# An early-fusion block: the queries and keys of two image pairs made over five images, the last expert stage in steps of one expert, and one normalization scaled later

### What does this kernel compute?

```python
h = tokens(x, txt)                                    # (8, 192, 64)
h = h + L0_attn(_layernorm(h), ...)
h = h + L0_ffn(_layernorm(h), ...)                    # softmax attention with RoPE, then a gated mixture of 8 experts
h = h + L1_attn(_layernorm(h), Wt, Wx, bh, Wa, ba)
h = h + L1_ffn(_layernorm(h), Wr, br, W1, b1, W2, b2, gamma, beta)

def _L1_attn_ref(inputs, Wt, Wx, bh, Wa, ba):
    q = jnp.einsum('bld,du->blu', inputs, Wt)         # UNITS = 32
    k = jnp.einsum('bld,ud->blu', inputs, Wx)
    beta = jnp.tanh(q[:, :, None, :] + k[:, None, :, :] + bh)
    alpha = jnp.einsum('bqku,u->bqk', beta, Wa[:, 0]) + ba[0]
    a = jax.nn.softmax(alpha, axis=-1)
    return jnp.einsum('bqk,bkd->bqd', a, inputs)

def _L1_ffn_ref(x, Wr, br, W1, b1, W2, b2, gamma, beta):
    routing_weights = jax.nn.softmax(jnp.mean(x, axis=1) @ Wr + br, axis=-1)   # one row per image
    expected_loads = routing_weights.sum(axis=0) * (N / B)
    scale = jnp.where(expected_loads > capacity, capacity / expected_loads, 1.0)
    routing_weights = jax.nn.softmax(routing_weights * scale, axis=-1)
    ...  # the two largest of 8 experts, their weights by softmax: w_dense
    h = jax.nn.gelu(jnp.einsum('nd,edf->enf', xf, W1) + b1[:, None, :], approximate=False)
    y = jnp.einsum('enf,efd->end', h, W2) + b2[:, None, :]
    out = jnp.einsum('ne,end->nd', w_dense, y).reshape(B, S, D)
    return _layer_norm(out + x, gamma, beta)
```

### Which lines change?

Three things change together. The scaling of Z moves behind the maxima of all eight images. In the tanh stage the transposes, keys and queries of pairs 2 and 3 are placed in images 0 to 4, one step in an image, and VectorE's seven key steps of a pair are split over two images; the inputs of the last stage for pairs 0 to 2 are normalized in images 5 and 6, from a centred copy in Y. In the last stage `hidden` makes one expert for one pair, `step(n)` the second pair of expert n - 1 and the first of expert n, over three pairs of PSUM banks; the first transposes of pair 3 come after nine of them. All eight images' second matrices are scaled on VectorE (before: six there, two on GpSimd), and GpSimd adds beta in two parts. The filler matmuls (`keep_busy`) go from 12 to 16.

```diff
@@ -40,6 +40,7 @@
 EARLY = 7
 POOLED = 6
 FT = (3, 4, 5, 6)
+EAGER = 8
 QK = (5, 0)
 XB = (0, 1, 3, 3)
@@ -331,17 +332,20 @@
             for m in range(POOLED):
                 pool.wait_ge(S["u3"], m + 1)
                 nc.gpsimd.tensor_tensor(BW0[:, m, :], silu[:, m % 2, :], bw[:, m % 2, :], ALU.mult).then_inc(S["bw"], 1)
-            for name in ("z3", "z4"):
-                for g in range(PAIRS):
-                    inv_root(name, g, rstd)
+            for g in range(PAIRS):
+                inv_root("z3", g, rstd)
+            for g in range(PAIRS - 1):
+                inv_root("z4", g, rstd)
+            def with_beta(t, n):
+                nc.gpsimd.tensor_tensor(H[:, t, :], H[:, t, :], c("beta")[0:P].unsqueeze(1).to_broadcast([P, n, D]),
+                                        ALU.add).then_inc(S["hb"], 1)
+
+            pool.wait_ge(S["z5"], PAIRS - 1)
+            with_beta(slice(0, NT - 4), NT - 4)
+            inv_root("z4", PAIRS - 1, rstd)
             pool.wait_ge(S["z5"], PAIRS)
-            nc.gpsimd.tensor_tensor(H[:, :, :], H[:, :, :], c("beta")[0:P].unsqueeze(1).to_broadcast([P, NT, D]),
-                                    ALU.add).then_inc(S["hb"], 1)
-            pool.wait_ge(S["hb"], 1)
-            pool.wait_ge(S["wbc"], 1)
-            for b in range(B - 2, B):
-                nc.gpsimd.tensor_tensor(W2S[:, b, :, :], c("e2").rearrange("p (e d) -> p e d", e=NE),
-                                        bc(wBC[:, b, :], D), ALU.mult).then_inc(S["w2p"], 1)
+            with_beta(slice(NT - 4, NT), 4)
+            pool.wait_ge(S["hb"], 2)
 
             def last_sum(g):
                 t = slice(4 * g, 4 * g + 4)
@@ -499,10 +503,10 @@
                     after(act, "al_mm", b * RND // 2 + r // 2 - 1)
                     nc.scalar.activation(TH[:, r % 4, :, :], ps[:, 3 * (r % 2):3 * (r % 2) + 3, 0:CW],
                                          ACT.Tanh).then_inc(S["tanh"], 1)
-                    if (b, r) in ((0, 3), (1, 1)):
-                        attention_rows(b + 2)
-                    if (b, r) in ((0, 5), (1, 3)):
-                        biased_keys(b + 2)
+                    if (b, r) in ((0, 5), (2, 5)):
+                        attention_rows(2 + b // 2)
+                    if (b, r) in ((1, 1), (3, 5)):
+                        biased_keys(2 + b // 2)
                     if r == 3 and b > 0:
                         softmax_exp(b - 1)
 
@@ -518,14 +522,14 @@
             last_features(1)
             last_features(2)
 
-            def gelus(c0, experts):
-                for e in experts:
-                    n = c0 * NE + e
-                    act.wait_ge(S["e1_mm"], n // 2 + 1)
+            def gelus(numbers):
+                for n in numbers:
+                    c0, e = n // NE, n % NE
+                    act.wait_ge(S["e1_mm"], n + 1)
                     nc.scalar.activation(G1[:, 2 * c0:2 * c0 + 2, e, :], ps[:, 2 * (n % 3):2 * (n % 3) + 2, 0:CW], ACT.Gelu,
                                          bias=c("b1")[:, e:e + 1]).then_inc(S["gelu"], 1)
 
-            gelus(0, range(NE))
+            gelus(range(EAGER))
             last_features(PAIRS - 1)
             act.wait_ge(S["rl_max"], 1)
             nc.scalar.activation(rt[:, 1, :], rt[:, 0, :], ACT.Exp, accum_out=rs[:, 1:2]).then_inc(S["rl_exp"], 1)
@@ -542,9 +546,9 @@
                 nc.scalar.activation(oT[:, g % 2, :], bank(6 + g % 2, 128, N), ACT.Identity, bias=b2rows[:, g:g + 1]
                                      ).then_inc(S["oT"], 1)
 
-            gelus(1, range(6))
+            gelus(range(EAGER, 2 * NE - 2))
             token_rows(0)
-            gelus(1, range(6, NE))
+            gelus(range(2 * NE - 2, 2 * NE))
             for g in range(1, PAIRS):
                 token_rows(g)
 
@@ -716,9 +720,8 @@
                 bk = 4 - 4 * (b % 2)
                 V_.tensor_reduce(head_columns(b, 0), ps[0:P, bk:bk + NH, 0:P], axis=X, op=ALU.max)
                 V_.tensor_reduce(head_columns(b, 1), ps[0:P, bk:bk + NH, P:3 * P], axis=X, op=ALU.max).then_inc(S["nmax"], 1)
-                if b == 1:
-                    dve.wait_ge(S["rstd"], ROOT["z2"] + 1)
-                    V_.tensor_tensor(Z[:, :, :], Z[:, :, :], bc(rstd[:, :], D), ALU.mult).then_inc(S["z2"], 1)
+            dve.wait_ge(S["rstd"], ROOT["z2"] + 1)
+            V_.tensor_tensor(Z[:, :, :], Z[:, :, :], bc(rstd[:, :], D), ALU.mult).then_inc(S["z2"], 1)
 
 
             def mean_square(g):
@@ -929,7 +932,6 @@
 
             norm(H, Z, "z3", (PAIRS - 1,))
             keys(1)
-            attention_queries(2)
             def shift_rows(b):
 
                 dve.wait_ge(S["al_mm"], (b + 1) * RND // 2)
@@ -976,34 +978,38 @@
                 seen(stats(H, g))
                 seen(moments(g))
                 variance(g)
+                t = slice(4 * g, 4 * g + 4)
+                n_centred[g] = marked(V_.tensor_tensor(Y[:, t, :], H[:, t, :], bc(mv[:, t, 0], D), ALU.subtract))
 
             def ffn_input(g):
 
                 dve.wait_ge(S["rstd"], ROOT["z4"] + g + 1)
-                for t in range(4 * g, 4 * g + 4):
-                    last = V_.tensor_scalar(XR[:, t, :, :], H[:, t, :].unsqueeze(1).to_broadcast([P, 2, D]), mv[:, t, 0:1],
-                                            rstd[:, t:t + 1], ALU.subtract, ALU.mult)
-                last.then_inc(S["z4"], 1)
-                standard(H, Z, rstd, g).then_inc(S["z5"], 1)
+                t = slice(4 * g, 4 * g + 4)
+                seen(n_centred[g])
+                V_.tensor_tensor(XR[:, t, :, :], Y[:, t, :].unsqueeze(2).to_broadcast([P, 4, 2, D]),
+                                 bc(rstd[:, t], D).unsqueeze(2).to_broadcast([P, 4, 2, D]), ALU.mult).then_inc(S["z4"], 1)
+                V_.tensor_tensor(Z[:, t, :], Y[:, t, :], bc(rstd[:, t], D), ALU.mult).then_inc(S["z5"], 1)
 
             for b in range(B):
                 shift_rows(b)
                 if b:
                     add_context(b - 1)
-                if b and b % 2 == 0:
-                    ffn_moments(b // 2 - 1)
-                if b == 0:
-                    keys(2)
+                if b in (0, 3):
+                    attention_queries(2 + b // 3)
                 divide_rows(b)
-                if b == 0:
-                    attention_queries(3)
-                if b and b % 2 == 0:
-                    ffn_input(b // 2 - 1)
+                for c0, part in ((), ((2, 0), (2, 1), (2, 2), (2, 3)), ((2, 4), (2, 5), (2, 6)), ((3, 0), (3, 1), (3, 2)),
+                                 ((3, 3), (3, 4), (3, 5), (3, 6)), (), (), ())[b]:
+                    key_part(c0, part)
+                if b in (2, 5, 6):
+                    ffn_moments((0, 1, 2)[(2, 5, 6).index(b)])
+                if b == 5:
+                    ffn_input(0)
+                if b == 6:
+                    ffn_input(1)
+                    ffn_input(2)
                 if b == B - 1:
                     feature_sums(0)
                 key_rows(b)
-                if b == 0:
-                    keys(3)
             feature_sums(1)
             add_context(B - 1)
             ffn_moments(PAIRS - 1)
@@ -1070,7 +1076,7 @@
             seen(n_products)
             V_.tensor_reduce(b2rows[0:D, :], wb2[0:D, 0:B:2, :], axis=X, op=ALU.add)
             V_.tensor_reduce(b2rows[D:128, :], wb2[D:128, 1:B:2, :], axis=X, op=ALU.add).then_inc(S["b2"], 1)
-            for b in range(2, B - 2):
+            for b in range(2, B):
                 scale_weights(b)
             dve.wait_ge(S["z5"], PAIRS)
 
@@ -1091,7 +1097,7 @@
                     last = V_.scalar_tensor_tensor(Y[:, t, :], Y[:, t, :], mv[:, t, 0:1], c("gamma")[0:P],
                                                    ALU.subtract, ALU.mult)
                 last.then_inc(S["y_mean"], 1)
-            dve.wait_ge(S["hb"], 1)
+            dve.wait_ge(S["hb"], 2)
             dve.wait_ge(S["y_mean"], PAIRS)
             dve.wait_ge(S["rstd"], ROOT["y"] + PAIRS)
             for t in range(NT - 4, NT):
@@ -1499,27 +1505,35 @@
                         contract(b, r - 2)
                     elif later:
                         contract(b - 1, RND - 2)
-                    if (b, r) in ((0, 2), (1, 0)):
-                        if b == 0:
-                            pe.wait_ge(S["h2"], PAIRS)
-                        else:
-                            pe.wait_ge(S["qp"], 3)
-                        attention_input(b + 2)
-                    if (b, r) in ((0, 4), (1, 2)):
-                        attention_keys(b + 2)
-                    if (b, r) in ((0, 6), (1, 4)):
-                        attention_products(b + 2)
+                    if (b, r) == (0, 2):
+                        pe.wait_ge(S["h2"], PAIRS)
+                        attention_input(2)
+                    if (b, r) == (2, 2):
+                        pe.wait_ge(S["h3"], 1)
+                        attention_input(3)
+                    if (b, r) == (0, 6):
+                        attention_keys(2)
```

(78 more changed lines are left out.)

### Where does the old version spend its time?

One profiled execution on the slowest core, in us unless ns is written; L12 is line 12 of the kernel. 1 busy time (PEld: TensorE's weight loads), 2 busy tenths in 40 slices (PEclk: granted clock), 3 DMA queues, 4 the chain that ended last, 5 costly groups with the idle time before them and its releaser, 6 DMA issues.

```text
span 331.5 us, 6990 instructions
## 1 busy us (share of the span) xinstructions
PE 281.8 (85%) x2844; PEld 159.0 (48%) x2844; DVE 205.1 (62%) x644; ACT 151.7 (46%) x233; POOL 71.1 (21%) x83
## 2 busy tenths in 40 slices
PE   0579899898999889989898699879999999749891
PEld 0138656667866334334333245445555655423560
DVE  0068887734786856776877854573537446736666
ACT  1014110024533832233242178868988887665410
POOL 8637273003342700010000110000101001120245
PEclk9999999659999999999999969999999999997996
DMA  7999500000000000000100101100000000000001
GB/s 217 330 280 247 124 2 0 2 2 2 6 2 1 2 0 0 2 0 1 20 0 2 18 2 13 18 9 2 2 2 3 2 0 3 2 0 0 2 13 36
DMA packets 10435, 11.33 MB, mean 34 GB/s; under 512 B 8170, under 2 KB 8429, under 8 KB 10147
## 3 DMA queue, kind: packets, MB, share of 16 engines
q1 hardware_dynamic: 9168, 8.06, 9.9%
q10 hardware_dynamic: 803, 2.38, 2.1%
q0 software_dynamic: 432, 0.45, 0.8%
HBM read 10.65 MB, written 0.69 MB: 34 GB/s over the span
## 4 chain that ended last, share of the span: by engine, by line
PE 60%; DVE 17%; ACT 12%; issue 6%; DMA 3%; POOL 1%; ACTq 1%; POOLq 0%; DVEq 0%
PE ps L226 55%; ACT SP_ L500 6%; DMA xP<-in_patches_dram 3%; DVE up_sb L896 2%; DVE up_sb L901 2%; PE ps L1475 1%; DVE stat L576 1%; ACT LQ_ L525 1%; ACT SP_ L434 1%; ACT mT L494 1%; DVE yrec L745 1%; DVE mx L718 1%; PE ps L1242 1%; DVE mv L582 1%; DVE SP_ L1063 1%
## 5 line engine op out<-in xcount | busy, mean ns | idle before, releaser
L500 ACT ACTIVATE SP_<-ps 128x1152 f32<-128x1152 f32 x64 | 68.7, 1129 | 13.0 <-PE ps L226 12.9
L300 POOL TENSOR_TENSOR rstd<-rstd,mhalf 96x4 f32<-96x4 f32 (+1 forms) x17 | 19.7, 1161 | 185.1 <-DVE rstd L587 184.9
L226 PE MATMUL ps<-TA,w 64*128 64x384 f32 (+1 forms) x240 | 53.1, 533 | 6.9 <-ACT LQ_ L525 2.6
L449 ACT ACTIVATE up_sb<-ps 128x384 f32<-128x384 f32 (+1 forms) x44 | 21.5, 491 | 49.1 <-PE ps L226 48.3
L226 PE MATMUL ps<-SP_,c 128*32 128x192 f32 x768 | 38.8, 336 | 3.0 <-ACT SP_ L500 1.8
L226 PE MATMUL ps<-RH,LQ_ 102*128 102x384 bf16 x192 | 39.7, 338 | 1.7 <-ACT SP_ L500 1.3
L226 PEld LDWEIGHTS ps<-SP_,c 128*32 128x32 f32 x768 | 22.9, 111 | 17.4 <-issue 11.3
L226 PEld LDWEIGHTS ps<-TA,w 64*128 64x128 f32 (+1 forms) x240 | 18.8, 183 | 24.8 <-issue 7.1
L226 PE MATMUL ps<-up_sb,c 128*64 128x192 f32 (+1 forms) x176 | 24.0, 352 | 2.1 <-DVE up_sb L901 2.0
L226 PEld LDWEIGHTS ps<-RH,LQ_ 102*128 102x128 bf16 x192 | 16.8, 101 | 18.7 <-ACT SP_ L500 8.8
L901 DVE TENSOR_TENSOR up_sb<-up_sb,ps 128x384 f32<-128x384 f32 (+1 forms) x33 | 18.3, 554 | 10.9 <-PE ps L226 5.6
(11 more groups left out here) (240 smaller groups left out, 459.4 us busy)
## 6 DMA issues: line engine op xcount, KB each, us to landing
LQ_<-in_rep_dram SPq DMA_DIRECT2D x8, 576.0 KB, 19.4
w<-in_w_dram ACTq DMA_DIRECT2D x1, 1345.5 KB, 12.0
c<-in_c_dram SPq DMA_DIRECT2D x1, 1181.0 KB, 16.1
xP<-in_patches_dram SPq DMA_DIRECT2D x3, 256.0 KB, 4.1
xP<-in_patches_dram ACTq DMA_DIRECT2D x3, 256.0 KB, 8.2
out_dram<-Y SPq DMA_DIRECT2D x8, 48.0 KB, 1.6
sel<-in_sel_dram POOLq DMA_DIRECT2D x1, 352.0 KB, 7.3
qrows<-qp SPq DMA_DIRECT2D x8, 36.0 KB, 1.9
```

The source lines that it names most:

```text
L226: return nc.tensor.matmul(out_, lhsT, rhs, start=start, stop=stop, **k)
L300: nc.gpsimd.tensor_tensor(part, part, mhalf[:, 0:tiles], ALU.pow).then_inc(S["rstd"], 1)
L449: nc.scalar.activation(silu[0:rows, m % 2, :], ps[0:rows, 3 * (m % 2), 0:CW], ACT.Silu).then_inc(S["silu"], 1)
L500: nc.scalar.activation(TH[:, r % 4, :, :], ps[:, 3 * (r % 2):3 * (r % 2) + 3, 0:CW], ACT.Tanh).then_inc(S["tanh"], 1)
```

### How long did it take before?

| | before |
|---|---|
| median of 2 runs | 335.87 us (335.05 to 336.69) |
| the profiled execution, its own time | 333.27 us |
| its span in the trace | 331.5 us |
| TensorE matmul busy | 281.8 us (85%) |
| VectorE busy | 205.1 us (62%) |
| ScalarE busy | 151.7 us (46%) |
| GpSimd busy | 71.1 us (21%) |
| chain that ended last | TensorE 60%, VectorE 17%, ScalarE 12%, issue 6%, DMA 3% |

### What happened to the run time?

Change in run time: -3.1%.

| | before | after |
|---|---|---|
| median | 333.99 us (329.89 to 336.69, 10 executions) | 321.26 us (320.77 to 325.76, 11 executions) |
| ratio after / before | | 0.969, 95% interval 0.9637 to 0.9742 |
| the profiled execution, its own time | 333.27 us | 323.68 us |
| its span | 331.5 us | 321.9 us |
| mean granted clock of TensorE, share of 2.4 GHz | 0.956 | 0.975 |

The kernel became faster. The medians (12.7 us apart) are of all executions; the ratio leaves out those over 1.5% above their kernel's fastest, which are many for the kernel before (one series of 25 of its executions ran from 329.37 to 338.25 us), so it shows less than the medians do.

A forecast was written before the change was run, and what follows sets the result against it. The prediction took a chain that changes engine as the bound and priced each part where it acts: 1.1 + 1.5 + 1.1 + 4.2 = 7.9 us off 335.87, giving 328.0 us, range 324.5 to 332.0.

The forecast's parts named there:

- the price of the clock at the scores: Score matmuls after TensorE's wait: whether the clock stays up without the gap is open; 1.5 us counted as gain.
- 1.1 us for the wait: Score maxima: scaling all Z behind the eighth maximum, where VectorE is idle, returns 1.1 us.
- The 7.9 us: Whole kernel: predicted total gain, 1.1 + 1.5 for the scores, 1.1 for the tanh stage, 4.2 for the last stage.
- the jam of VectorE work: Tanh stage: pair 3's key steps delay image 1's maximum by 1.7 us while TensorE stands 1.79 us; this goes.
- work lost from image 1 that had filled waits: Tanh stage: less filler work in image 1 gives some of the gain back, leaving 1.1 us net.
- Eight Gelus ending earlier: Last stage: single experts over three bank pairs take about 0.9 us each, so eight end some 3 us earlier.
- the denser VectorE work ahead: Before the last image: denser VectorE work takes back 0.5 us of the last stage's gain.
- The start of the mixture behind the weights: Last stage: without GpSimd's concurrent 2.48 us of weight scaling, the first mixture starts about 1.5 us sooner after the weights.
- The longer hidden sequence: Last stage: a longer sequence of hidden products takes back 0.6 us.
- The way from the router to the weights: Last stage: the broadcast of the weights comes 0.8 us earlier.
- The strongest way to the other side: Last 45 us: single-expert steps leave TensorE small gaps, its clock falls, time ends near 339 us; slower overall: chance 0.04.

### Why was the prediction right on the direction and wrong on the size?

The forecast was 328.0 us, with a range of 324.5 to 332.0; the median is 321.26 us. The direction and the gain of over 2% were right, the range missed by 3.2 us.

**The main cause of the result, and of what it has beyond the forecast,** is one VectorE instruction that was moved: the scaling of Z (1.21 us) stood between two score maxima and made TensorE wait 1.23 us, and in the wait or one image behind it TensorE's granted clock fell from 2.4 to 1.2 GHz, where it stayed for some 10 to 14 us. With the instruction moved, the way from the first maximum to the first exponential fell from 19.71 to 13.91 us. That is the largest of the three gains in the profiled executions (5.80 us, beside 5.11 in the last stage and 2.45 in the tanh stage). By the medians of kernels with one part alone it is no larger than the last stage's: the moved instruction alone brought the kernel from 334.0 to 329.26 us, the last stage alone to 328.97, the tanh stage alone to 331.69. Undone in the changed kernel, the move cost 4.9 us (326.14 in place of 321.26 us), and with the wait kept but filled with matmuls that kernel took 322.70 us.

**The step that failed: the price of the clock at the scores.** The forecast called the clock open and counted 1.5 us, a mean of nothing and some 3 us, beside 1.1 us for the wait. With the wait filled by matmuls the stretch took 14.86 us: so of the 5.80 us 0.95 were the wait's and 4.85 the clock's. The rows of the kernel before and of the changed one show where these lay:

```profile
67.92 2.79 PE L1242 MATMUL ps<-eyes,mx 96*128 96x96 f32 x16
...
64.82 1.81 PE L1248 MATMUL ps<-eyes,mx 96*128 96x96 f32 x16
```

The four later images cost 2.03 us each at the low clock and 1.42 us at the high one (2.4 us), these transposes of the maxima 1.0 us more, and the fillers and first products behind them the rest. In three other profiled executions with the wait the clock fell one image later, and the fall was worth 3.35 us (18.21 us for the stretch). The sum should have had 0.95 + 4.85 = 5.8 us where it had 2.6.

How often the clock falls there is less certain. In the four profiled executions with the wait it fell, in the four without it or with it filled it did not. But 12 of 32 timed executions of the kernel before took 329.4 to 331.2 us at a mean clock of 0.970 to 0.980, the others 333.1 to 338.3 us at 0.947 to 0.961, and one of the four with the move undone took 322.58 us at 0.986. Being spared this fall would fit these, but none of them has a trace. So the size of the fall was mis-priced for certain, while its chance stays open: the traces say more than one in two, the timed executions leave room for a third without it.

**The starting point.** The 7.9 us were taken off 335.87 us, a median of two executions. Ten gave 333.99 us. That is 1.9 us of the 6.7 us between forecast and median; the other 4.8 us are the gain's. The forecast also held everything outside the changed places at its time; in the profiled execution of the changed kernel the clock fell in the mixture, which took 3.45 us more.

**The tanh stage: mechanism right, size too small.** The forecast had 1.1 us: 1.7 us for the jam of VectorE work that held up image 1's maximum, less 0.6 us for work lost from image 1 that had filled waits, as the matmuls only move. With this part alone the stage took 87.76 us against 89.59 to 90.29 us untouched. From the transposes of image 0's attention rows to the last maximum nothing changed at all, 66.08 and 66.07 us: by the starts of these transposes the image with the jam took 12.05 us and now takes 10.74, and the next two take 11.10 and 11.09 in place of 10.44 each, so the removed jam (1.61 us, near the forecast's 1.7) pays exactly for the three steps that arrived there (0.30 + 0.66 + 0.65 us, though their matmuls take 0.52, 0.89 and 0.86 us). The whole gain lies ahead of that, where images 0 and 1 lost the same three steps: 21.69 us with this part alone, 23.59 us with the last stage's alone, 1.9 us less. So the move itself freed 1.9 us and cost 1.6, a gain of 0.3 us where the forecast had a loss of 0.6; with the jam that makes 1.9 us. The other 0.5 us of the 2.45 between the two profiled executions is most likely the clock, which was low at the stage's start in both, and longer in the kernel before (its first 24 products with Wa took 2.15 us there and 1.92 us in the changed kernel; high, they take 1.18); no run isolates it.

**The last stage: each term near, the clock again missing.** Eight Gelus ending earlier, less the denser VectorE work ahead, was forecast as 3.0 - 0.5 = 2.5 us and measured 2.72. The start of the mixture behind the weights was forecast as 1.5 us and measured 1.70 (3.45 to 1.75): with no scaling on GpSimd beside it, VectorE's small product of 128 by 64 took 0.22 us in place of 1.06, and the second scaling 0.68 in place of 1.54. The Trainium skill, in SBUF — State Buffer, section "SBUF: two separate sides", says that a VectorE operation with two inputs from SBUF and one of GpSimd that reads SBUF lock each other out for a whole instruction; the trace of before fits that, with VectorE 0.84 and 0.86 us longer beside two GpSimd scalings of 1.24 us each:

```profile
306.85 1.06 DVE L1067 TENSOR_TENSOR wb<-wBC,c 128x64 f32<-128x64 f32 x1
...
298.34 0.22 DVE L1073 TENSOR_TENSOR wb<-wBC,c 128x64 f32<-128x64 f32 x1
```

The first of these rows is of the kernel before, the second of the changed one. The longer hidden sequence was forecast as 0.6 us lost and measured 0.63.

The way from the router to the weights was forecast as 0.8 us and gave 1.32 us where the clock stayed high. VectorE's routing chain took 7.55 us in both kernels, from the router's product to the end of this:

```profile
303.93 0.21 DVE L1056 TENSOR_TENSOR Vall<-rt,eyes 8x64 f32<-8x64 f32 x1
305.51 0.43 PE L226 MATMUL ps<-Vall,ones 8*128 8x64 f32 x2
...
296.74 0.21 DVE L1062 TENSOR_TENSOR Vall<-rt,eyes 8x64 f32<-8x64 f32 x1
297.01 0.43 PE L227 MATMUL ps<-Vall,ones 8*128 8x64 f32 x2
```

In the kernel before (first pair) the product with the weights started 1.37 us after its input was done, as TensorE was late with the work ahead of it: eight hidden products that began at 304.02 us, behind twelve fillers that took 3.60 us, part of them at the low clock. In the changed kernel (second pair) it started at once, behind sixteen fillers of 3.63 us and four hidden products. An estimate from the rows: the eight products had only to wait for a Gelu that ended near 303.1 us, so at most some 0.9 of the 1.37 us are the clock's, and the rest is the finer order's; no run parts the two. With the last stage's edit alone this way was 0.8 us longer than before (10.20 against 9.39 us), as sixteen fillers ahead of the weights' product took 5.79 us at the low clock and 3.63 us at the high one. The forecast priced them at the high clock only.

**What did not come about.** The strongest way to the other side was that many small waits of the one-expert steps lower the clock in the last 45 us and end near 339 us. In the changed kernel the clock of that stretch was lower only at its very end, and six of eight Gelus ran back to back (5.03 us). But the low clock did come, at the router's small products, in two of the four profiled executions with the new last stage (with the last stage alone, and in the changed kernel with the fillers at the scores), and cost 2.1 and 2.3 us. It is not the one-expert steps that bring it: the kernel with the tanh part alone, which has the old last stage, took 10.28 us there too, against 9.26 to 9.39 us in the others with the old one.

The Trainium skill, in TensorE: Matmul & The Clock Gate, section "What's actually happening", says that the low clock is the default and that activity lifts it, with no level between the two. The traces agree: matmuls in the idle time kept the fall at the scores away, and an image's score matmuls take either 0.75 or 1.29 us.

### What carries over to other kernels?

A wait of TensorE of about one microsecond is to be priced twice: once for itself, and once for the clock that may fall in it, which here cost more than three times as much as the wait (3.35 to 4.85 us beside 0.95). Look for instructions of other engines in front of which TensorE stands although nobody needs their result yet, and move them behind the stretch; where they cannot move, matmuls into unused columns did nearly as well (14.86 us in place of 13.91). Fillers ahead of a product that others wait for are cheap only at the high clock: sixteen took 3.63 us and delayed nothing, or 5.79 us and delayed the product by 2.1 us.

### What did the runs show of the hardware that was not expected?

The clock does not fall at the same place in every execution, nor at every such wait. After the same wait of 1.23 us it was low in the next image's scores in the profiled execution of the kernel before, and only from the image after that on in three others. The wait of 1.79 us in image 2 left the contraction behind it at 1.18 us in the kernel before and at 2.11 us with the fillers at the scores. A last-stage sequence with the same instructions and the same times up to the router (13.14 us) ran its fillers in 3.63 us in one execution and in 5.79 us in another. In the mixture, untouched by any edit, the clock fell in three of the eight profiled executions, after one of the waits of 0.73 us that every one of the eight has there; that cost about 3 us (119.7 against 116.2 to 116.9 us). At the start of the tanh stage, behind a wait of 1.31 us that all eight have, it was low in all eight. The Trainium skill, in TensorE: Matmul & The Clock Gate, section "What's actually happening", says of the clock's rise that its point varies from run to run of one kernel. The traces show the same of its fall.

What decides among these cases is left open: no run here isolates it. It also means that a gain in the clock at one place may be partly lost at another, and that small effects need many executions: the kernel before spread over 9 us.
